# Sums by level, filling matmuls and the first shift of attention in a kernel of two spiral scans

## What was changed

Four things are changed.

- In the first scan the first sums of levels 4 to 9 are made in one pass of all 8 images, after the sums of levels 0 to 3 of both groups of images. The second scan keeps its order.
- The outer sums come in two portions: those of levels 10 to 17 in slots 0 to 5, those of levels 18 to 25 in slots 6 to 11; before, all of them stood in slots 0 to 4. The products of levels 10 to 17 wait for the first portion alone.
- Two idle matmuls stand between the first two batches of near products, and `fill` gives idle matmuls from level 1 on instead of level 3.
- The shift of job 0 is made in two halves of the queries. GpSimd puts it into a matrix that is zero elsewhere, TensorE turns it so that it lands on the partitions where the queries need it, and VectorE and ScalarE copy it there from PSUM, without HBM. Ten row tiles instead of 14 stand before the first `key_energies`; in steps 0 to 3 of job 0 two row tiles are made instead of one, and the keys of job 2 are projected in step 0. The two rows of the shift move from 54 to 32 in each half of the partitions.

```diff
-OUTER_SUMS = chunk_sums(OUTER, LONGEST)
+OUTER_PARTS = [chunk_sums({c for c in OUTER if (LEVEL[c] >= OUTER_SECOND) == second}, LONGEST) for second in (False, True)]
+OUTER_SUMS = [(part * len(OUTER_PARTS[0]) + op[0] if op[0] else 0, *op[1:]) for part in range(2) for op in OUTER_PARTS[part]]
...
-OUTER_SPREAD = (4, 2, 2, 1, 1)
+def first_order(n, engine):
+
+    early, late = range(FIRST_PART[engine]), range(FIRST_PART[engine], len(FIRST_SUMS[engine]))
+    if n == 0:
+        parts = [(GROUPS[0], early), (GROUPS[1], early), (ALL_IMAGES, late)]
+    else:
+        parts = [(GROUPS[0], early), (GROUPS[0], late), (GROUPS[1], early), (GROUPS[1], late)]
...
+OUTER_SPREADS = [(2, 1, 1, 1, 1, 1), (0,) * 6 + (1,) * 6]
...
-OWN_WARM = 1
+OWN_WARM, NEAR_WARM = 1, 2
...
 def fill(lv):
 
-    if lv < 3:
+    if lv < 1:
         return 0
...
-EARLY_ROWS = MT + MT - 2
+EARLY_ROWS = MT + 2
+CATCHING_UP = 4
+
+
+def rows_in(j, s):
+
+    if j == 0 and s < CATCHING_UP:
+        return [EARLY_ROWS + 2 * s, EARLY_ROWS + 2 * s + 1]
+    return [row_number(j + 1, MT - 2 + s)]
...
             for batch in range(FIRST_NEAR):
                 near_products(n, batch)
+                if batch == 0:
+                    idle_products(NEAR_WARM)
...
-            if u == 0:
-
-                pe.wait_ge(shift_placed[i % 2], 64 * (i // 2 + 1))
+            if i == 0 and n == 0:
+
+                for copied_by in shift_copied:
+                    pe.wait_ge(copied_by, h + 1)
+            elif u == 0:
+
+                pe.wait_ge(shift_placed[i % 2], 64 * ((i + 1) // 2))
 
             if (i, u) == (0, 0):
-                pe.wait_ge(row_summed, EARLY_ROWS - 2)
+                pe.wait_ge(row_summed, EARLY_ROWS - 1)
...
+        def turn_first_shift(h):
+
+            pe.wait_ge(first_shifted, 2 * (h + 1))
+            if h == 0:
+                pe.wait_ge(v_ready, tasks(0, 1))
+            else:
+                pe.wait_ge(kq_ready, tasks(2, 1))
+            for m in range(MT // 2):
+                mm = nc.tensor.matmul(misc_ps[0:SHIFT_ROWS, tile(m)], placed_shift[:, h * MT // 2 + m, :], ident_r[:],
+                                      start=True, stop=True)
+            mm.then_inc(first_turned, 1)
+
         def attention(j, s):
 
             key_energies(j, 2 * s)
             key_energies(j, 2 * s + 1)
-            row_energies(j + 1 + (s + 6) // MT, (s + 6) % MT)
+            first, *second = rows_in(j, s)
+            row_energies(*divmod(first, MT))
+            if j == 0 and s == 0:
+                project_keys_queries(2, 1)
+            if j == 0 and s == 2:
+                turn_first_shift(1)
+            for n in second:
+                row_energies(*divmod(n, MT))
```

More of the change, by code:

```diff
@@ L218 @@
 OUTER = {c for c in CHUNKS[1] if RINGS // 2 <= RING[c] < RINGS}
+OUTER_SECOND, OUTER_LAST = 18, 11
+assert BATCHES[BATCH_OF[OUTER_SECOND]].start == OUTER_SECOND
 SHARES = {"vector": [START, CHUNKS[0] - START - NEXT - INNER], "gpsimd": [NEXT, INNER]}
@@ L284, in outer_slots @@
-def outer_slots():
[L286 to L293, removed]
+def first_order(n, engine):
[4 more added lines that the diff above has]
+        parts = [(GROUPS[0], early), (GROUPS[0], late), (GROUPS[1], early), (GROUPS[1], late)]
+    out = []
+    for images, numbers in parts:
+        start = len(out)
+        out += [(images, m, start + FIRST_SUMS[engine][m][1]) for m in numbers]
+    return out, [len(out) - (len(late) if part == 0 else 0) for part in range(2)]
@@ new lines @@
+FIRST_ORDER = [{engine: first_order(n, engine)[0] for engine in SHARES} for n in range(2)]
+FIRST_DONE = [{engine: first_order(n, engine)[1] for engine in SHARES} for n in range(2)]
+FIRST_ATTENDED = {engine: len(FIRST_SUMS[engine]) for engine in SHARES}
+OUTER_SPREADS = [(2, 1, 1, 1, 1, 1), (0,) * 6 + (1,) * 6]
+def outer_slots():
+    slots, first = [[] for _ in range(LEVELS)], 0
+    for part, spread in zip(OUTER_PARTS, OUTER_SPREADS):
+        ends = [sum(spread[:n + 1]) / sum(spread) for n in range(len(spread))]
+        times = [80 + 1.2 * columns_of(op) for op in part]
+        so_far = 0
+        for n, time in enumerate(times):
+            share = (so_far + time / 2) / sum(times)
+            slots[next(m for m, end in enumerate(ends) if share < end)].append(first + n)
+            so_far += time
+        first += len(part)
@@ L338, in late_slots @@
         first = max(levels.start - LOOK_BACK, CHUNK_LAST[CHUNK_OF[BATCHED[levels.start][0]]] + 1)
+        if OUTER_SECOND <= levels.start < CHUNK_STARTS[2]:
+            first = max(first, OUTER_LAST + 1)
         for source, *run in sums:
@@ L450 @@
 LOW_COPY = {"q": 0, "k": 1}
-TOP_ROW = 54
+COPY_ROWS = [slice(DQK * place, DQK * (place + 1)) for place in (0, 1, 3)]
+TOP_ROW = 2 * DQK
+SHIFT_ROWS = ROW_GROUP + TOP_ROW + 2
 LN2 = math.log(2.0)
@@ L522, in first_count @@
 def first_count(n, engine, part):
-    total = len(FIRST_SUMS[engine])
-    return ((n + 1) * len(GROUPS) - 1) * total + (total if part else FIRST_PART[engine])
+    return sum(len(FIRST_ORDER[m][engine]) for m in range(n)) + FIRST_DONE[n][engine][part]
 def fill(lv):
-    if lv < 3:
+    if lv < 1:
         return 0
@@ L608, in tasks, with half_rows @@
     return first + (h if in_scan(i) else h + 1)
+def half_rows(h):
+    return slice(h * MT // 2, (h + 1) * MT // 2)
 def half(h):
@@ L727, in rows_ps @@
         n = row_number(i, m)
-        return [psum[0], psum[3], psum[1]][n % 3] if n < EARLY_ROWS else [psum[0], psum[3]][m % 2]
+        return [psum[0], psum[3], psum[1]][n % 3] if n < EARLY_ROWS else [psum[3], psum[0]][m % 2]
     def keys_queries_ps(i, h):
@@ L822, in first_sum, with copied_for, first_sums_of @@
         return op.tensor_tensor(sums, ins[0], ins[1] if before == 0 else sums, ALU.add)
[L824 to L830, removed]
+    def copied_for(n, images):
+        return copies(n + 1) if images.stop == IMAGES else copies(n) + images.stop
+    def first_sums_of(engine, wait_ge, op, n, numbers):
+        start = n * len(FIRST_ORDER[0][engine])
+        for number in numbers:
+            images, m, before_number = FIRST_ORDER[n][engine][number]
+            _, before, kind, block, _ = FIRST_SUMS[engine][m]
+            wait_ge(copied, copied_for(n, images))
             if before:
-                wait_ge(first_summed[engine], start + offset + before)
-            first_sum(op, n, before, kind, block, GROUPS[group]).then_inc(first_summed[engine], 1)
+                wait_ge(first_summed[engine], start + before_number)
+            first_sum(op, n, before, kind, block, images).then_inc(first_summed[engine], 1)
     def attended_first_sums(engine, wait_ge, op, j, s):
@@ L839, in attended_first_sums @@
         if 0 <= step < steps:
[L840 to L843, removed]
+            total = FIRST_ATTENDED[engine]
+            first_sums_of(engine, wait_ge, op, 1, range(step * total // steps, (step + 1) * total // steps))
     @block.sync
@@ L852, in load_heads @@
                 for g in range(COPIES):
-                    rows = slice(DQK * g, DQK * (g + 1))
+                    rows = COPY_ROWS[g]
                     sp.dma_start(wk_rows[n][:, rows], wk).then_inc(heads_in, 16)
@@ L856, in load_heads @@
                     for first in (0, ROW_GROUP):
-                        rows = slice(first + DQK * g, first + DQK * (g + 1))
+                        rows = slice(first + COPY_ROWS[g].start, first + COPY_ROWS[g].stop)
                         sp.dma_start(bq_rows[n][rows, :], bq.rearrange("(d a) -> d a", a=1)).then_inc(heads_in, 16)
@@ L877, in store_shift @@
         def store_shift(i):
[L879 to L882 removed]
+            if is_job(i) and i > 0:
+                sp.wait_ge(shift_turned, i)
+                positive(sp, shift_placed[i % 2], 64 * ((i - 1) // 2))
                 sp.dma_start(shift_row[i % 2].rearrange("a (m p) -> (a m) p", p=P), turned[i % 2][:]
@@ L886, in place_shift @@
         def place_shift(i):
-            if is_job(i):
-                sp.wait_ge(shift_stored[i % 2], 16 * (i // 2 + 1))
+            if is_job(i) and i > 0:
+                sp.wait_ge(shift_stored[i % 2], 16 * ((i + 1) // 2))
                 for g, h in ((0, 0), (0, 1), (1, 0), (1, 1)):
@@ L933, in _ @@
         nc.gpsimd.memset(idle[:], 0.0).then_inc(ones_filled, 1)
+        pool.wait_ge(ones_filled, 2)
+        for m in range(MT):
+            nc.gpsimd.tensor_copy(placed_shift[:, m, :], idle[:, 0:SHIFT_ROWS]).then_inc(shift_cleared, 1)
         def late_sum(n, before, source, f, run):
@@ L981, in log_sums @@
                 return
-            turn = LOG_TURNS * i
-            pool.wait_ge(shrink_ready, i + 1)
+            turn = LOG_TURNS * (i - 1)
+            pool.wait_ge(shrink_ready, i)
             nc.gpsimd.tensor_tensor(ratio[:], shrink[i % 2][:], total[i % 2][:], ALU.mult).then_inc(log_turn, 1)
@@ L997, in shift_values @@
                 return
-            turn = LOG_TURNS * i + 6
+            turn = LOG_TURNS * (i - 1) + 6
```

(82 more changed lines are left out.)

76 lines of the change are left out of this document (63 added, 13 removed).

## The program it belongs to

```python
def step(g, inp):                       # a scan: 1,024 of these, all images at once
    ci, ni, nm, nc = inp
    local = g[:, ci, :]
    neigh = (g[:, ni, :] * nm[None, :, None]).sum(axis=1) / nc
    u = jnp.concatenate([local, neigh], axis=-1)
    y_sc = jnp.tanh(u @ w1 + b1) @ w2 + b2
    return g.at[:, ci, :].set(local + y_sc[:, None] * w_y[None, :]), None

def attention(x):                       # twice; the first has a factor gamma
    q, k, v = x @ Wq + bq, x @ Wk + bk, x @ Wv + bv
    attn = softmax(einsum('bnd,bmd->bnm', q, k))
    return einsum('bnm,bmc->bnc', attn, v) + x
```

## Baseline

| what | us |
| --- | --- |
| median of 3 runs | 883.45 (882.13 to 885.51) |
| the profiled execution | 882.59 |
| its span, slowest core | 881.0 |
| TensorE matmul busy | 813.4 (92%) |
| VectorE busy | 590.8 (67%) |
| ScalarE busy | 560.8 (64%) |
| GpSimd busy | 459.8 (52%) |
| first scan, from its first sums to the last level | about 18 to 257 |
| attention, from its first projection to the last output | about 257 to 648 |
| second scan | about 648 to 881 |

### Profiler output for the unedited kernel

One profiled execution on the slowest core, in us unless ns is written; L12 is line 12 of the kernel. 1 busy time (PEld: TensorE's weight loads), 2 busy tenths in 40 slices (PEclk: granted clock), 3 DMA queues, 4 the chain that ended last, 5 costly groups with the idle time before them and its releaser, 6 DMA issues.

```text
span 881.0 us, 20964 instructions; the slowest of 8 cores (879.0 to 881.0 us)
## 1 busy us (share of the span) xinstructions
PE 813.4 (92%) x4292; PEld 532.3 (60%) x4292; DVE 590.8 (67%) x2260; ACT 560.8 (64%) x1338; POOL 459.8 (52%) x1188
## 2 busy tenths in 40 slices
PE   2878999999999999999999999999897899999998
PEld 1666777778863444444555555555465677767775
DVE  2876665556758777777777777776577666555564
ACT  4356676435657888877888888888535667643332
POOL 2878664452101655555555555556767867545210
PEclk9899999999999999999999999999989999999999
DMA  7000000000000000000000000000000000001012
GB/s 219 8 1 3 1 2 2 2 1 8 2 20 13 15 14 15 14 14 9 9 13 15 13 14 14 15 14 2 3 1 1 2 3 1 2 13 47 28 50 61
DMA packets 18185, 15.08 MB, mean 17 GB/s; under 512 B 6544, under 2 KB 14736, under 8 KB 18064
## 3 DMA queue, kind: packets, MB, share of 16 engines
q1 hardware_dynamic: 17200, 13.22, 5.7%
q10 hardware_dynamic: 864, 0.53, 0.3%
HBM read 5.22 MB, written 4.33 MB: 11 GB/s over the span
## 4 chain that ended last, share of the span: by engine, by line
PE 69%; issue 9%; POOL 9%; DVE 6%; ACT 4%; DMA 2%; SPq 0%; POOLq 0%; DVEq 0%; ACTq 0%
PE psum L1604 14%; PE psum L1728 11%; PE psum L1557 11%; PE psum L1611 9%; PE psum L1572 4%; PE psum L1687 4%; PE psum L1751 3%; POOL probs_low L975 2%; PE psum L1736 2%; ACT hidden L1398 2%; PE psum L1734 2%; PE psum L1733 2%; PE psum L1708 2%; DVE pre L1128 2%; POOL near L822 2%
## 5 line engine op out<-in xcount | busy, mean ns | idle before, releaser
L1398 ACT ACTIVATE hidden<-pre,reach 128x40 f32<-128x40 f32 (+14 forms) x488 | 144.6, 342 | 202.4 <-DVE pre L1126 167.9
L975 POOL TENSOR_TENSOR probs_low<-probs,probs_high 128x512 fp32r<-128x512 f32 x128 | 164.4, 1284 | 141.7 <-DVE probs_high L1266 140.5
L1238 DVE TENSOR_REDUCE top<-psum 128x1 f32<-128x1024 f32 x128 | 156.1, 1224 | 60.5 <-PE psum L1708 59.2
L945 POOL TENSOR_TENSOR near<-near,state 128x8 f32<-128x8 f32 (+4 forms) x458 | 97.6, 232 | 186.0 <-DVE state L1183 179.5
L1604 PEld LDWEIGHTS psum<-hidden,w_wide 128*128 128x128 f32 x984 | 136.1, 190 | 91.3 <-issue 87.4
L1604 PE MATMUL psum<-hidden,w_wide 128*128 128x40 f32 (+15 forms) x984 | 156.2, 280 | 28.3 <-ACT hidden L1398 25.8
L1464 ACT ACTIVATE probs<-psum 128x512 f32<-128x512 f32 x256 | 138.6, 595 | 38.2 <-PE psum L1687 37.2
L1470 ACT ACTIVATE psum<-psum,top 128x1024 f32<-128x1024 f32 x128 | 139.4, 1089 | 27.1 <-DVE top L1238 27.1
L1611 PE MATMUL psum<-idle 128*128 128x512 bf16 (+1 forms) x526 | 145.6, 376 | 3.6 <-ACT state L1341 3.6
L1557 PE MATMUL psum<-near,w_sum 128*128 128x32 f32 (+8 forms) x728 | 109.9, 288 | 6.2 <-POOL near L819 2.7
L1126 DVE TENSOR_TENSOR pre<-psum,ready 128x32 f32<-128x32 f32 (+14 forms) x476 | 84.9, 211 | 33.1 <-PE psum L1604 32.8
(11 more groups left out here) (129 smaller groups left out, 1169.5 us busy)
## 6 DMA issues: line engine op xcount, KB each, us to landing
kq<-kq SPq DMA_DIRECT2D x29, 128.0 KB, 2.2
state<-x_cells SPq DMA_DIRECT2D x7, 512.0 KB, 12.1
y_cells<-state SPq DMA_DIRECT2D x7, 512.0 KB, 3.2
kq<-shift_row SPq DMA_DIRECT2D x61, 4.0 KB
state<-x_cells SPq DMA_DIRECT2D x2, 256.0 KB, 14.8
y_cells<-state SPq DMA_DIRECT2D x2, 256.0 KB, 2.6
kq<-kq_more SPq DMA_DIRECT2D x3, 128.0 KB, 2.2
w_own<-L_conv_w ACTq DMA_DIRECT2D x2, 128.0 KB, 9.9
```

The lines of the kernel that those rows point to most:

```text
L975: nc.gpsimd.tensor_tensor(probs_low[n % 2][:], probs[u % PROBS], probs_high[n % 2][:], ALU.subtract).then_inc(probs_split, 1)
L1238: nc.vector.reduce_max(top[i % 2][:, m:m + 1], rows_ps(i, m)[:], AX_X, negate=True).then_inc(row_max, 1)
L1398: nc.scalar.activation(hidden[lv % 2][h][:, 0:wide], pre[lv % 2][:, h, 0:wide], ACT.Tanh, scale=reach[n][:, h:h + 1]).then_inc(tanh_done, 1)
```

## Timing with the edit

About level: a run takes 0.35% more time than it did.

| | us |
| --- | --- |
| before, median of 20 runs | 884.13 |
| changed, median of 20 runs | 887.48 |
| ratio changed / before | 1.0035 (95% interval 1.0026 to 1.0045) |
| span of the profiled execution, slowest core | 885.0 (before 881.0) |

The medians take in all runs; the ratio leaves out those in which one die was disturbed, and is the number to go by: the kernel became about 3.1 us slower, where 9.7 us less were forecast.

What follows compares the result with a forecast made beforehand. Steady attention, bound by TensorE (9.55 us busy in 10), was taken as untouched; gains at three starts, 5 + 4 + 0.7 = 9.7 us, turn 883.45 into 873.8 us, with 8 chances in 10 for 868.5 to 879.5 us.

Steps and rivals of the forecast that it cites:

- counted as free: First scan, between levels 2 and 3: half the outer sums' 2.39 us on VectorE moves to levels with gaps, gaining 1 us.
- start of attention: From first row sum to first key energies and steps 0 to 3: 7.5 us earlier, part returned, net gain 4 us.
- First sums in one pass, and the clock at the start: First scan: 2.5 us from TensorE's wait for GpSimd, 1.5 us from the clock; with outer sums' 1 us, 5 us.
- The outer sums of the second scan: Start of the second scan: outer sums save about 1.5 us; net 0.7 us after the idle matmuls.
- The first key energies of attention come 7.5 us earlier: Start of attention: with ten row tiles and no HBM transfer, key energies start near 275.5 instead of 283.11 us.
- The four row tiles made later: Attention steps 0 to 3: 4.8 us of row sums against about 2 us ScalarE slack; 3 us return, turns 0.5 us.
- Two idle matmuls cost up to 0.8 us in the second scan: Start of the second scan: two idle matmuls at low clock cost up to 0.8 us.
- one way to a slower kernel: Start of attention: catching-up steps return all 7.5 us, low clock adds 5 us, idle matmuls paid; about 888 us; slower 0.04.

## Afterwards

### Why the prediction was wrong

The kernel was forecast to get 9.7 us faster and got about 3.1 us slower, ratio 1.0035. The main cause is one step: moving half of VectorE's outer sums (sums of neighbouring cells for later levels) behind levels 6 to 11 was counted as free, because levels there leave VectorE gaps. They don't, for these sums. In the same slots GpSimd makes the sums of levels 26 to 49, two inputs from SBUF, 384 elements at a time, 1.55 us each, and a VectorE sum with two inputs from SBUF that starts meanwhile stands until GpSimd's operation ends: one of 48 elements took 1.48 us, and all 48 that started well inside such an operation ended 0.06 to 0.16 us after it. VectorE became busy 4.96 of 5 us, the steps between levels 8 and 12 took 12.99 instead of 9.04 us in the first scan and 13.12 instead of 9.67 in the second, 7.4 us together, and TensorE, short of work, fell to half clock (granted 0.50, 1.2 GHz) there on all eight cores. With GpSimd's sums put off to level 12 and VectorE's left alone, the same stretch took 9.0 us and that sum 0.23 us, though the kernel as a whole took 894.71 us, as GpSimd's sums then held up later levels. With all of the outer sums put back behind levels 0 to 4, the stretch took 9.1 and 9.4 us. With GpSimd's pieces cut to about 0.54 us each, which also took their total from 6.2 to 4.3 us, and nothing else changed, the stretch took 9.6 and 9.5 us and the kernel 880.31 us, ratio 0.9953 to before: with most of this one cost gone the change gains about 4 us.

The rest of the forecast 9.7 us is missing mostly at the start of attention, where 0.7 of 4 us came in the median, and in costs that were not forecast; both are below. The trace of the kernel before had the wait already: on core 4 a VectorE sum of 8 elements took 0.38 us when it started inside a GpSimd operation, and 0.16 us when it didn't.

The Trainium skill (SBUF — State Buffer, section "Who interferes with whom") states that a VectorE instruction with two SBUF inputs contends with a GpSimd instruction that reads SBUF, and that the pair of ports they share is an exclusive lock, which the first one holds for its whole instruction. The traces agree: 1.48 us against 0.23 us for the same sum, while GpSimd's 384 elements, which began first, take 1.52 to 1.59 us beside VectorE's sums and 1.54 to 1.58 us without them in the kernel before. It goes the other way round too: GpSimd's sum of 72 elements took 0.78 us when a VectorE sum of 256 elements was under way, and 0.37 us in the kernel before with none. VectorE's additions with one input from PSUM, 0.16 to 0.27 us each, don't stretch beside the same GpSimd operations. By the same section a VectorE instruction with at most one SBUF input, outside the two-port modes, does not contend with GpSimd, and the trace agrees here too.

Point by point:

- **First sums in one pass, and the clock at the start: right in the sum, in part by luck.** Forecast were 2.5 us for TensorE's wait for GpSimd, 1.5 us for the clock and 1 us for the outer sums, 5 us in all. Measured: level 0 starts 3.5 us earlier and level 3 4.9 us, the wait fell from 2.71 to 0.35 us, and no core has low clock at 26 to 38 us, where before all eight had. But the parts hang together: with the outer sums left behind levels 0 to 4, level 0 came 3.7 us earlier and level 3 only 0.9 us (ratio 1.0012). VectorE's outer sums were the next limit behind GpSimd's first sums; once those are early, halving the outer sums is worth 4 us at level 3, not 1.
- **The outer sums of the second scan: the same step.** Forecast was a gain of 1.5 us. Levels 0 to 3 took 2.8 us less, levels 8 to 12 3.45 us more.
- **The first key energies of attention come 7.5 us earlier: right.** On core 4 the first key energies come 9.4 us earlier, of which 2.3 us were gained in the scan: 7.1 us.
- **The four row tiles made later cost 3 us, the rest fitting into ScalarE's slack, and the turns 0.5 us: mis-sized.** Steps 0 to 3 of the first job took 16.7 us on core 4 instead of 10.4, 6.3 us more. The slack wasn't to be had: ScalarE stood still for 1.8 of 12 us in these steps too (10.20 busy), and TensorE for 4.2. A row tile passes through three engines, two buffers hold the tiles of the steps, and TensorE waited about 1 us for a buffer before two of them; that the tiles so come one behind the other is read from these waits, and no run tests it. The four row sums alone are 5.1 us (1.09 and 0.19 us for the read of the sum), the copy of the shift 0.6 us. What is left is 0.7 to 1.1 us on the four cores that kept full clock, where 4 us were forecast; on the other four, with half clock between 278 and 292 us, it is 0.1 to 0.4 us on three and a loss of 1.0 us on the fourth. With the start of attention as before and the rest of the change left in, the ratio was 1.0024 against 1.0035, within the intervals of each other, so no gain of this part shows over the whole kernel.
- **Two idle matmuls cost up to 0.8 us in the second scan: about right.** They took 1.06 us at half clock; without them, and without those of levels 1 and 2, level 0 of the second scan came 0.75 us sooner, and the whole kernel came out the same (1.0028).
- **Not forecast:** 1.1 us more between first and last output of attention, 1.5 us more before the second scan's level 0, and 1.2 us more in its levels 12 to 122.
  - The first has low clock in it on three cores only, at 617 us, where none had it before. The other five took 351.9 to 352.3 us against 351.0 to 351.2 before. It comes with the old start of attention too (351.9 us in the median); its cause stays open.
  - Of the second the idle matmuls explain half. Another 0.4 us goes with VectorE's first sums: each now waits for the images' copies by itself, nine of them take 1.74 us instead of 1.39, and TensorE stands 1.15 to 1.40 us for them instead of 0.78 on all cores, without the idle matmuls as well. No run takes this wait out alone. Low clock isn't new here: seven of eight cores had 6.8 us of it before and took 8.3 to 8.9 us. In the changed kernel the two cores that had 3.4 us took 7.8 to 7.9 us, the six that had 6.8 us took 9.5 to 10.3.
  - The third is spread over many levels, by up to 0.35 us each; its cause stays open.

The prediction named one way to a slower kernel, ending at about 888 us: catching-up steps at the start of attention that give back everything, and low clock after them. That is partly what happened there, but it isn't what made the kernel slower, and that 888 us lies near the measured 887.48 is luck.

### What to carry to other kernels

An idle engine is not a free slot: before an operation moves there, look at what an engine that it may have to wait for, here GpSimd, does at that time, and at the length of that one operation, since this is what a short one can be made to wait. A share of idle time of an engine is no slack either when the work to be put there passes through three engines and two buffers in turn; count it at its full length. When a start is moved forward, look for the second limit right behind the first one: here the earlier first sums alone brought level 3 forward by 0.9 us, and by 4.9 us together with the outer sums in two portions.

### What the runs showed of the hardware

- GpSimd's add of 384 elements (two images, eight runs of 24 cells) took 1.55 us, of 192 (one image, eight runs of 24 cells) 0.54 us, and of 192 in another form (eight images, one run of 24 cells) 0.85 us. Half of the elements took about a third of the time, and the same number took 0.54 or 0.85 us: the form of the access counts beside the number of elements.
- Where low clock falls differs from core to core in one execution, and it moved with changes made elsewhere. With the start of attention as before and the rest of the change left in, the stretch from the last output of attention to level 0 of the second scan took 7.7 us on the four cores that kept full clock, and 9.5 and 9.8 us on the two that had 6.8 us of half clock in it, with the same instructions. Since the metric is the slowest core, this can blur differences of 1 to 2 us: the cores of the changed kernel spread from 879.7 to 885.0 us, those of the kernel before from 879.0 to 881.0.
